# Attention and FFN kernel: in units without a middle job, the value product between the third and the fourth score

## The edit

A unit has no middle job in 66 of the 256 cases; where it is also not the second of its group of eight (`U % KT != 1`), which leaves 58 units from the second on, the value product is issued after the third score and ahead of the second half of the second chunk and the fourth score. In the other units it stays behind the fourth score. Nothing is added or removed.

```diff
+def value_early(U):
+    return not middle(U) and U % KT != 1
...
                         if pos < CHUNKS:
                             half_chunk(pos, kh)
                         if U < NU:
                             score(U, 2 * i + kh)
-                    if 0 < U <= NU and i == 1:
-                        value_product(U - 1)
+                        if 0 < U <= NU and (i, kh) == (1, 0 if value_early(U) else 1):
+                            value_product(U - 1)
```

## The computation

```python
xn = _layernorm(x, axis=-1)
# attention, per batch and head (S = 1024, D = 8)
scores = jnp.einsum('bhqd,bhkd->bhqk', q, k) * scale + bias[None]
attn = jax.nn.softmax(scores, axis=-1)
ctx = jnp.einsum('bhqk,bhkd->bhqd', attn, v)
attention = ctx.transpose(0, 2, 1, 3).reshape(B, S, E) @ Wo + bo
# FFN (width 352); fp4_linear quantizes both operands in blocks of 16
h = silu(fp4_linear(xn, w_gate)) * fp4_linear(xn, w_up)
out = x + attention + fp4_linear(h, w_down)
```

## The kernel as it stood

| | before |
|---|---|
| median of 3 runs | 858.97 us (858.61 to 860.21) |
| the profiled execution, its time / its span | 858.46 / 856.7 us |
| PE busy | 778.5 us (91%) |
| DVE busy | 695.4 us (81%) |
| ACT busy | 652.2 us (76%) |
| POOL busy | 416.5 us (49%) |
| granted TensorE clock, mean | 0.961 |
| chain that ended last | PE 66%, DVE 17%, ACT 6%, POOL 6% |

### One profiled run, no edit

One profiled execution on the slowest core, in us unless ns is written; L12 is line 12 of the kernel. 1 busy time (PEld: TensorE's weight loads), 2 busy tenths in 40 slices (PEclk: granted clock), 3 DMA queues, 4 the chain that ended last, 5 costly groups with the idle time before them and its releaser, 6 DMA issues.

```text
span 856.7 us, 13894 instructions
## 1 busy us (share of the span) xinstructions
PE 778.5 (91%) x4939; PEld 232.0 (27%) x4939; DVE 695.4 (81%) x792; ACT 652.2 (76%) x1342; POOL 416.5 (49%) x413
## 2 busy tenths in 40 slices
PE   3289998989999999899899999999999999998986
PEld 2012232223232333222232333222222323232322
DVE  7797886888989897788888887888888898989710
ACT  4206886878888888778788888887888888888885
POOL 7365263482628373662545462761717362442442
PEclk9657998999999999989999999999999999999999
DMA  5920002013102010050101011050102000000000
GB/s 149 243 51 1 2 2 76 2 50 100 39 1 51 2 67 10 14 149 1 39 2 38 3 45 45 2 160 2 38 2 50 3 14 2 2 1 2 2 2 25
DMA packets 32828, 31.85 MB, mean 37 GB/s; under 512 B 4344, under 2 KB 26552, under 8 KB 32760
## 3 DMA queue, kind: packets, MB, share of 16 engines
q1 hardware_dynamic: 32760, 30.96, 13.4%
HBM read 15.91 MB, written 15.04 MB: 36 GB/s over the span
## 4 chain that ended last, share of the span: by engine, by line
PE 66%; DVE 17%; ACT 6%; POOL 6%; issue 3%; DMA 1%; SPq 0%; POOLq 0%; ACTq 0%; DVEq 0%
PE low L1078 23%; PE mx L1048 21%; DVE neg_max L934 13%; PE low L1067 6%; ACT probs L728 4%; PE low L1116 3%; PE low L1101 2%; PE low L1095 2%; PE low L1034 2%; PE mx L1127 2%; PE low L1108 2%; ACT pv_s L825 1%; POOL mb L537 1%; DVE am L905 1%; PE low L1030 1%
## 5 line engine op out<-in xcount | busy, mean ns | idle before, releaser
L934 DVE TENSOR_REDUCE neg_max<-mx 128x1 f32<-128x1024 f32 x512 | 614.1, 1220 | 99.5 <-PE mx L1048 91.4
L728 ACT ACTIVATE probs<-low 128x512 f32<-128x512 f32 x1024 | 558.7, 607 | 141.1 <-PE low L1067 135.2
L1048 PE MATMUL mx<-k_op,q_op 51*128 51x512 bf16 x1024 | 320.1, 398 | 42.0 <-DVE neg_max L934 21.8
L1067 PE MATMUL low<-q_op,k_op 53*128 53x512 bf16 x1024 | 334.4, 389 | 12.7 <-ACT probs L728 9.1
L1078 PE MATMUL low<-probs,v_op 128*32 128x512 f32 x2048 | 275.7, 611 | 0.3
L1048 PEld LDWEIGHTS mx<-k_op,q_op 51*128 51x128 bf16 x1024 | 61.8, 95 | 318.2 <-issue 171.5
L1067 PEld LDWEIGHTS low<-q_op,k_op 53*128 53x128 bf16 x1024 | 74.7, 93 | 91.6 <-ACT probs L728 81.9
L630 POOL CAST neg_parts<-neg_max 128x16 bf16<-128x16 f32 x31 | 6.8, 219 | 167.1 <-DVE neg_max L934 102.1
L537 POOL TENSOR_SCALAR mb<-mb 128x960 f32<-128x960 f32 (+2 forms) x17 | 58.7, 3456 | 27.5 <-DVE mb L925 26.2
L1078 PEld LDWEIGHTS low<-probs,v_op 128*32 128x32 f32 x2048 | 40.5, 108 | 67.5 <-issue 32.2
L618 POOL TENSOR_TENSOR x_s<-x_s,down_s 128x128 f32<-128x128 f32 x32 | 14.6, 455 | 80.5 <-ACT down_s L761 57.9
(11 more groups left out here) (128 smaller groups left out, 589.8 us busy)
## 6 DMA issues: line engine op xcount, KB each, us to landing
q_op<-q_rows SPq DMA_DIRECT2D x32, 192.0 KB, 3.8
k_op<-k_rows SPq DMA_DIRECT2D x32, 192.0 KB, 4.8
q_rows<-qp SPq DMA_DIRECT2D x8, 384.0 KB, 2.6
k_rows<-kp SPq DMA_DIRECT2D x8, 384.0 KB, 2.9
x_s<-in_L_attn_inputs_dram SPq DMA_DIRECT2D x8, 256.0 KB, 3.8
q_rows<-qp SPq DMA_DIRECT2D x8, 256.0 KB, 2.9
k_rows<-kp SPq DMA_DIRECT2D x8, 256.0 KB, 3.1
out_dram<-o_s SPq DMA_DIRECT2D x8, 256.0 KB, 2.6
```

Of the source, the lines that this page charges most:

```text
L728: nc.scalar.activation(probs[U % 3][:, 2 * g + x, :], bank("exp", U, j), ACT.Exp).then_inc(st_free, 1)
L934: nc.vector.tensor_reduce(to, slot("max", pos)[:], AX.X, ALU.max, negate=True).then_inc(mx_free, 1)
L1048: ins = nc.tensor.matmul(slot("max", pos)[:, 512 * kh:512 * kh + 512], q, k, start=True, stop=True)
L1067: nc.tensor.matmul(bank("exp", U, j), k_op[quad][r, g, kt * P:(kt + 1) * P], q_op[quad][r, g, half * HALF:(half + 1) * HALF], start=True, ...
```

## Expected

VectorE's two reductions, 2.44 us, were taken to bound units without a middle job. About 12 runs losing 0.6 us gave 7 us at most, lowered to 5.5 for shorter runs: 864.5 us, 8 times in 10 between 859.5 and 871.

## Timing with the edit

The kernel now needs 1.3% more time.

The kernel with the change took 869.86 us (median of 4 runs, 868.77 to 872.13) against 859.08 us (median of 4) before: 10.8 us more. The ratio of the runs is 1.0134, with a 95% interval of 1.0107 to 1.0161 (the quotient of the two medians is 1.0125, inside it).

What follows compares the result with a forecast made beforehand.

Steps and rivals of the forecast that it cites:

- The direction: Whole kernel: slower by over 0.2%, given a chance of 0.75; within 0.2%, 0.13.
- the mechanism: Second chunk complete 1.0 us later, its reduction releasing the next unit's second chunk late; up to 0.5 us lost between neighbours.
- That TensorE isn't the limit in these units: Units without a middle job: VectorE is the limit, and TensorE waits 0.44 us for it in unit 112.
- That VectorE's reductions set the pace before: Units without a middle job, old order: two reductions of 1.22 us, 2.44 us, ruled over a loop of 1.95 us.
- The length of the loop: Second chunk to next unit's second chunk: 0.23 + 1.0 + about 0.4 + 1.22 + 0.1, together about 3.0 us.
- The loss in a run of neighbouring changed units: Units 107 to 112 lose about 1 us, some 0.4 returns in 113; about 12 runs at 0.6, 7 us at most.
- The same walk: Units 107 to 112: VectorE's other jobs fall into the new idle time, and where they are, little is lost.
- The lone units: Changed units between middle jobs lose almost nothing, since the job covers the wait.
- The way to the other side: Value product covers fourth score's waits, up to 0.2 us in 58 units; some 4 us won, 855 us; faster: 0.12.

## Review

### Why the prediction was half right

The forecast was 864.5 us, 5.5 us more than before; 10.8 us more were measured. The direction and the mechanism held, the size did not.

**The main cause.** The scores that TensorE computes for the row maxima (a chunk, in two halves) rotate through two slots, and the reduction of a unit's second chunk on VectorE releases the next unit's second chunk. A value product between the two halves makes the chunk complete 1.0 us later. In neighbouring changed units that closes a loop of 3.02 us a unit, where the four exponentials and the two reductions would allow about 2.46. Three runs show it. With only the fourth score late and the halves together, the 256 units took 1.0 us more than before. With the two scores together and only the half chunk late, the kernel took 885.8 us, and 859.0 before (that order also costs time of its own). With 53 of the late chunks' reductions shortened from 1.22 to 0.69 us, the changed and the old order took the same time in the units (769.4 and 769.3 us), where the full reductions had made 10.0 us of difference. These 10.0 us hold both waits that pass through this reduction, the loop and the second one below.

**That TensorE isn't the limit in these units** was right: its busy time fell from 778.5 to 774.8 us while the kernel got longer, and in the loop it waited up to 0.88 us a unit for a reduction. That VectorE's reductions set the pace before was right too: with 53 of them shortened and the old order kept, the kernel took 849.2 us, 9.8 us less than before.

**The length of the loop**, forecast at about 3.0 us, was right: 1.32 us to the second half, 0.42 to the reduction, 1.28 to the release, 3.02 measured.

**The loss in a run of neighbouring changed units** is the term that failed. The prediction walked units 107 to 112 to 1 us lost and held that 0.4 us would come back in unit 113, whose fourth score had waited for ScalarE anyway; with 12 such runs at 0.6 us it had 7 us at most, and took 5.5. Measured, 1.4 us were lost by the start of unit 113, and that unit took 3.67 us instead of 3.44. Nothing came back, since ScalarE was as late as TensorE: in unit 113 the job that TensorE does ahead of the second chunk (a middle job) now waited 0.28 us for an exponential, the second chunk 0.16 us for VectorE and the fourth score 0.27 us for ScalarE. This last 0.23 us isn't the loop's: with the reductions shortened the unit took 3.67 us as well, and with only the fourth score late 3.85. It answers to unit 112's late score. Over units 107 to 113 the loss was 1.66 us and not 0.6. The other long runs of neighbours lost 0.9 to 1.3 us when the units with the second wait, told below, had the old order (1.28 us in units 45 to 50, 0.86 in 170 to 175, 1.34 in 202 to 206), and with the whole change up to 2.04 us. The run of units 92 to 97 lost 1.68 us, but there a part can belong to the lower granted clock, which lasted 10.2 us instead of 6.8.

The same walk held that VectorE's other jobs fall into the idle time and little is lost where they are. Where such jobs had made a unit long before, that held: unit 109 took 3.15 us, and 3.38 before. But they didn't shorten the loop: ahead of the late reduction VectorE was idle for 0.67 us in unit 110 and for 0.10 us in 111, and from second chunk to second chunk it was 3.02 and 3.03 us.

**What was left out** is the second wait. In eleven of the changed units a transpose through a chunk slot follows, and the chunk behind it needs the slot whose reduction the value product used to cover. With these eleven units in the old order, units 22 to 255 took 2.8 us less. The prediction priced the loop from second chunk to second chunk only, and put this wait at nothing by not counting who takes a slot in between.

**The lone units**, between units with middle jobs, were forecast to lose almost nothing, which was right: with the change in the 14 units alone that have a middle job and no turned results behind them, the kernel took 856.9 us, ratio 0.9996.

**The way to the other side**, that the value product covers the fourth score's wait, is real. The prediction put it at up to 0.2 us in each of 58 units and at some 4 us in all, without saying how the one gives the other (58 times 0.2 us would be 11.6). It was worth up to 0.49 us in a unit that has chunks (224), but 0.23 us of it went again in the next unit, and in the runs of neighbours the loop took more. In the last units, which have no chunks left, more of it remained: unit 254 took 1.62 us instead of 2.45, 0.34 us went again in 255, and units 246 to 255 gained 1.4 us together.

The Trainium skill, page "Perfetto Trace Analysis", section "Identifying Performance Opportunities", reads a gap that repeats over a stretch on the engine that should be saturated as a possible sign of too little SBUF or PSUM for the next tile. The trace agrees so far: TensorE's gap of 0.88 us recurs ahead of the second chunks of the loop, and its releaser is the reduction that empties the slot. But there were two slots before as well, and what grew is the time for which one is held. A third slot wasn't tried.

### What to carry to other kernels

Where a tile is written in several pieces, its buffer is held from the first piece to the end of its consumer. Work placed between the pieces lengthens that hold; work placed ahead of the first piece or behind the last does not (behind the last, the units took 1.0 us more here; between the pieces, 10.0). Before moving an instruction, go around each ring of buffers that it crosses (write, consume, release), include everything else that takes a slot of the same ring, and compare the sum with the time of the busiest engine per round. A piece of work that looks free to move may be what covers another engine's latency, and a delay that is common to all the engines isn't given back by the slack that one of them had (here the unit behind a run was forecast to give back 0.4 us and lost 0.23 more).

### What the runs showed of the hardware

- A half chunk and a score that lie in different halves of the array's rows start within 0.01 us of each other where neither waits, and the next such pair starts 0.22 us after them. Two scores in the same half, one behind the other, put the value product 0.21 us further back (0.53 against 0.32 us) and made the loop 3.23 instead of 3.02 us. The Trainium skill, page "TensorE: Matmul & The Clock Gate", section "Part 3: Packing small matmuls — row/col tiling", has matmuls in different parts of the array run concurrently; these rows agree.
- The hand-over between the engines, in this loop: VectorE's reduction started 0.42 us after the start of the matmul (0.39 us long) that completes its chunk, and the matmul that it releases 0.06 us after its end (421.66 to 421.72).
- In unit 94 TensorE waited 2.85 us, before and after, and just behind that wait the granted clock fell from 2.4 to 1.2 GHz. At the lower level the pairs followed each other by 0.40 to 0.43 us and no longer 0.22, and the next matmul started 1.87 us after the value product's start and no longer 1.00. The level lasted 6.8 us in the trace of before and 10.2 us in that of after; in the traces of the runs above it was 3.4 to 10.2 us. What sets its length isn't shown here.
- The opening's wait for the first gathered keys was not the same in every execution: 14.4 to 18.8 us in the profiled executions of kernels whose opening is the same, and the openings took 67.1 to 73.0 us. A difference of 3 us in one span is therefore no evidence, and stages have to be compared.
